# Weight rounding spread over ScalarE and GpSimd, and a new order of work between the attention and the gated layers

### What is the reference?

```python
# x: 16 sequences of 512 tokens, 128 features; 8 query heads, 2 key heads, head size 128
q = (x @ wq).reshape(Bq, Tq, N_KV, N_REP, HEAD_DIM)
k = einsum(x @ wk_down, wk_up); v = einsum(x @ wv_down, wv_up)    # latent size 32 per key head
scores = einsum(q, k) * HEAD_DIM ** (-0.5), causal mask, softmax
x = layernorm(x + einsum(probs, v) @ wo)
h = silu((x @ w1.T) * w1_s) * ((x @ w2.T) * w2_s)                 # 128 -> 512
h = gelu((h @ h1.T) * h1_s)                                       # 512 -> 512
h = gelu((h @ h2.T) * h2_s)                                       # 512 -> 512
x = layernorm(x + (h @ w3.T) * w3_s)                              # 512 -> 128
```

### Which lines change?

The eleven pieces of the later layers' weights are rounded by ScalarE (`ACT.Copy`) and their rests subtracted by GpSimd, each in the order of the steps of sequences 0 and 1; the maxima of the rests stay on VectorE. The first tile is split in the last sequence, chunk 0 of its gates is computed there, and chunk 1 right behind that sequence, ahead of the choice between the two copies, always with three products. The order of ScalarE's work on the first tile changes, and so does TensorE's. The last reciprocal root of the first normalisation is made on VectorE from a bit guess and three Newton steps, spread over the first tile, and the two table loads for it go; the rest of the last squares goes from GpSimd to VectorE.

```diff
                         seq.append((what, -1))
             return seq
 
+        def weights_at(b, k):
+
+            if b == 0 and k in (2, 4, 6):
+                m = (k - 2) // 2
+                return m, (w1_hi[:], w2_hi[:], w3_hi[:].rearrange("p c n -> p (c n)"))[m], (
+                    w1_lo[:], w2_lo[:], w3_lo[:].rearrange("p c n -> p (c n)"))[m], raw_hi[:, m * F:(m + 1) * F]
+            if b == 0 and k in (12, 14, 16, 18):
+                c = (k - 12) // 2
+                return 3 + c, h1_hi[:, c, :], h1_lo[:, c, :], raw_lo[:, c * F:(c + 1) * F]
+            if b == 1 and k in (13, 15, 17, 19):
+                c = (k - 13) // 2
+                return 3 + FC + c, h2_hi[:, c, :], h2_lo[:, c, :], raw_hi[:, c * F:(c + 1) * F]
+            return None
+
         def two_before(t):
             return not isinstance(t, int) or t >= 2
 
...
                 sp.dma_start(x_f[:, 1, :], xT[value(b)]).then_inc(s_x_again, 16)
                 stack_max(b, par, 1)
                 if isinstance(b, int) and b == 1:
-                    sp.wait_ge(s_prep, PREP_RAW)
+                    sp.wait_ge(s_w_lo, 3)
                     sp.dma_start(raw_hi.rearrange("p (c n) -> p c n", c=FC), h2T).then_inc(s_load["h2"], 16)
                 if left:
                     stack(b + 1, 1 - par, 1)
...
                         wait(pool, s_again_hi, b + 1)
                         nc.gpsimd.tensor_tensor(x_lo[:, 1, :], x_f[:, 1, :], x_hi[:, 1, :].bitcast(F32),
                                                 ALU.subtract).then_inc(s_again_lo, 1)
-                    elif what == "st" and k % NK in group_ended:
-                        causal(b, group_ended[k % NK] + NP * (k // NK))
+                    elif what == "st":
+                        if k % NK in group_ended:
+                            causal(b, group_ended[k % NK] + NP * (k // NK))
+                        found = weights_at(b, k - len(item_of[0])) if isinstance(b, int) else None
+                        if found:
+                            m, hi, lo, raw = found
+                            pool.wait_ge(s_w_hi, m + 1)
+                            nc.gpsimd.tensor_tensor(lo, raw, hi.bitcast(F32), ALU.subtract).then_inc(s_w_lo, 1)
 
             causal(0, 0)
             batches(pool, batch)
-            square_rest(NB - 1)
 
 
             def newton(t, n):
...
                 for c in range(FC):
                     if left:
                         a_rest(t + 1, c)
-                    if before and c < NEWTON:
-                        newton(t - 1, c)
+                    if before and c != 2:
+                        newton(t - 1, min(c, 2))
 
             batches(pool, tile)
             for n in range(NEWTON):
...
                     elif what == "po":
                         key_sums(b, k)
                     elif what == "pv":
+                        if isinstance(b, int) and b == NB - 1 and k == NI + 1:
+                            first_gates(0)
                         values(b, par, k)
                     elif what == "q":
                         q_proj(b + k // G, k % G)
...
                 mm(bank_b[:], mean_exact[:], sq_hi[:], start=True, stop=False)
                 mm(bank_b[:], mean_exact[:], sq_lo[:], start=False, stop=True).then_inc(s_var, 1)
 
+            def first_gates(c):
+
+                wait(pe, f_x_lo, 1)
+                wait(pe, *((s_exp, NK * NB) if c else (s_mx, NX * NB)))
+                w = slice(c * P, (c + 1) * P)
+                z1, z2 = (bank_max, bank_s)[c]
+                three(z1[:], w1_hi[:, w], w1_lo[:, w], x_hi[:, 0, :], x_lo[:, 0, :]).then_inc(f_a, 1)
+                three(z2[:], w2_hi[:, w], w2_lo[:, w], x_hi[:, 0, :], x_lo[:, 0, :]).then_inc(f_a, 1)
+
             batches(pe, batch)
+            first_gates(1)
 
 
             bank_d, bank_v = bank_a, bank_b
...
                     turn_back(t - 1)
 
             def mlp():
-                layer_a(0, 0, 0)
-                layer_a(0, 0, 1)
+                layer_a(0, 0, 2)
                 out_proj(NB - 1, (NB - 1) % 2)
-                layer_a(0, 0, 2)
                 layer_a(0, 0, 3)
                 var(NB - 1)
                 batches(pe, tile)
...
                         A(x_hi[:, 1, :], x_f[:, 1, :], ACT.Copy).then_inc(s_again_hi, 1)
                     elif what == "st":
                         exponentials(b, k)
+                        found = weights_at(b, k - len(item_of[0])) if isinstance(b, int) else None
+                        if found:
+                            m, hi, lo, raw = found
+                            act.wait_ge(*((s_load["w123"], 48) if m < 3 else (s_load["h1" if m < 3 + FC else "h2"], 16)))
+                            A(hi, raw, ACT.Copy).then_inc(s_w_hi, 1)
                     elif what == "ln":
                         denominator_ln(b, k)
                     elif what == "den":
...
             act.wait_ge(s_prep, PREP_ALL)
             a_chunk(0, 0)
             a_chunk(0, 1)
+            a_round(0, 0)
+            a_chunk(0, 2)
+            a_round(0, 1)
             first_norm_squares(NB - 1)
+            a_chunk(0, 3)
+            a_round(0, 2)
             first_norm_copy(NB - 1)
-            a_round(0, 0)
-            for c in range(2, FC):
-                a_chunk(0, c)
-                a_round(0, c - 1)
-            a_round(0, FC - 1)
+            a_round(0, 3)
 
             def act_step(t, layer, c, left):
                 if layer == "a":
...
                 if two_before(t):
                     result(t - 2, par)
                 b_chunk(t, FC - 1)
-                if isinstance(t, int) and t == 0:
-
-                    nc.scalar.preload_act_table_set("natural_log_exp_and_others")
-                    first_norm_b(NB - 1)
-                    nc.scalar.preload_act_table_set("gelu_and_others")
                 for layer, c in mlp_order(left):
                     act_step(t, layer, c, left)
                 if not left:
...
                 prep(V.tensor_copy(mean_exact[:], mean_of[:]))
                 assert count[0] == PREP_WVO
 
+            def split_x1(t, par):
+                if isinstance(t, int) and t == 0:
+                    dve.wait_ge(s_x1, 1)
+                    dve.wait_ge(s_k, G * NB)
+                source = x1[:, bass.ds(value(t * T), T)]
+                V.tensor_copy(x_hi[:, par, :], source).then_inc(f_x_hi, 1)
+                wait(dve, f_x_hi, t + 1)
+                V.tensor_tensor(x_lo[:, par, :], source, x_hi[:, par, :].bitcast(F32), ALU.subtract).then_inc(f_x_lo, 1)
+
             def mlp_weights(b, k):
                 if b == 0 and k == 1:
                     attention_output_weights()
-                if b == 0 and k == 2:
-                    dve.wait_ge(s_load["w123"], 48)
-                    dve.wait_ge(s_load["small"], 80)
-                    split_weight(w1_hi[:], w1_lo[:], raw_hi[:, 0:F])
-                if b == 0 and k == 4:
-                    split_weight(w2_hi[:], w2_lo[:], raw_hi[:, F:2 * F])
-                if b == 0 and k == 10:
-                    split_weight(w3_hi[:].rearrange("p c n -> p (c n)"), w3_lo[:].rearrange("p c n -> p (c n)"),
-                                 raw_hi[:, 2 * F:3 * F])
-                    assert count[0] == PREP_RAW
-                if b == 0 and k in (12, 14, 16, 18):
-                    c = (k - 12) // 2
-                    dve.wait_ge(s_load["h1"], 16)
-                    split_weight(h1_hi[:, c, :], h1_lo[:, c, :], raw_lo[:, c * F:(c + 1) * F])
-                if b == 1 and k in (13, 15, 17, 19):
-                    c = (k - 13) // 2
-                    dve.wait_ge(s_load["h2"], 16)
-                    split_weight(h2_hi[:, c, :], h2_lo[:, c, :], raw_hi[:, c * F:(c + 1) * F])
-
                 if b == 1 and k in (2, 3):
+                    dve.wait_ge(s_w_lo, k - 1)
                     lo = (w1_lo, w2_lo)[k - 2]
                     prep(V.tensor_reduce(low_parts[:, k - 2:k - 1], lo[:].bitcast(F32), AX_X, ALU.max,
                                          apply_absolute_value=True))
                 if b == 1 and k in (4, 6, 8, 10) or b == NB - 2 and k in (4, 8, 12, 16):
                     c = k // 4 - 1 if b > 1 else (k - 4) // 2
                     lo, at = (h2_lo, 2 + FC + c) if b > 1 else (h1_lo, 2 + c)
+                    dve.wait_ge(s_w_lo, 2 + at)
                     prep(V.tensor_reduce(low_parts[:, at:at + 1], lo[:, c, :].bitcast(F32), AX_X, ALU.max,
                                          apply_absolute_value=True))
                 if b == 1 and k == 12:
+                    dve.wait_ge(s_w_lo, 3)
                     prep(V.tensor_reduce(low_parts[:, 2 + 2 * FC:3 + 2 * FC],
                                          w3_lo[:].rearrange("p c n -> p (c n)").bitcast(F32), AX_X, ALU.max,
                                          apply_absolute_value=True))
...
                     prep(V.tensor_reduce(has_low[:], low_parts[:], AX_X, ALU.max))
```

(39 more changed lines are left out.)

### What did one profiled run look like?

How to read it: one execution, slowest core, us unless ns; L and a number is a source line. 1 busy time by engine, 2 the same in 40 slices (tenths; PEclk the granted TensorE clock), 3 DMA queues, 4 the chain that set the end, 5 groups by cost and what they waited for, 6 DMA issues and landing times.

```text
span 910.3 us, 17799 instructions
## 1 busy us (share of the span) xinstructions
PE 847.5 (93%) x5058; PEld 570.9 (63%) x5058; DVE 643.3 (71%) x1864; ACT 556.1 (61%) x989; POOL 298.9 (33%) x572
## 2 busy tenths in 40 slices
PE   5888899999999999999999789999999999999994
PEld 4444455656656566655654357777777777777772
DVE  3769977777777777777776235777777777777753
ACT  2134656666666666666666566666666666666662
POOL 1022332333423434234333222333333333333332
PEclk9579999999999999999999888999999999999997
DMA  5332322322323223232221000000000000000000
GB/s 156 76 89 60 103 65 73 87 64 70 86 68 83 68 71 85 68 82 67 72 69 29 3 0 1 13 13 12 12 12 12 12 12 12 12 12 12 12 12 23
DMA packets 30162, 42.81 MB, mean 47 GB/s; under 512 B 9776, under 2 KB 10800, under 8 KB 29872
## 3 DMA queue, kind: packets, MB, share of 16 engines
q1 hardware_dynamic: 28928, 41.98, 17.7%
q10 hardware_dynamic: 1200, 0.41, 0.2%
HBM read 12.48 MB, written 4.19 MB: 18 GB/s over the span
## 4 chain that ended last, share of the span: by engine, by line
PE 52%; issue 28%; POOL 9%; DVE 7%; ACT 2%; DMA 1%; SPq 1%; POOLq 1%; DVEq 0%; ACTq 0%
PE bank_max L569 10%; PE bank_s L601 9%; PE bank_pv L622 8%; PE bank_pv L611 8%; POOL newton_t L474 5%; PE bank_b L670 3%; POOL qs L478 3%; PE bank_pv L691 2%; PE bank_max L573 2%; PE bank_pv L692 2%; PE bank_a L502 1%; PE bank_a L528 1%; PE bank_a L504 1%; PE bank_a L503 1%; DVE mx L1036 1%
## 5 line engine op out<-in xcount | busy, mean ns | idle before, releaser
L835 ACT ACTIVATE probs<-bank_s 128x512 f32<-128x512 f32 (+1 forms) x352 | 183.6, 557 | 151.2 <-PE bank_s L601 149.9
L691 PE MATMUL bank_pv<-qs,h_hi 128*128 128x512 f32 x512 | 206.7, 404 | 13.1 <-POOL qs L478 12.4
L692 PE MATMUL bank_pv<-qs,h_hi 128*128 128x512 f32 x512 | 205.3, 401 | 0.0
L1040 DVE CUSTOM_DVE_ANT_0 bank_max<-bank_max,max_mask 128x384 f32<-128x384 f32 (+1 forms) x256 | 157.8, 637 | 51.5 <-issue 48.0
L569 PE MATMUL bank_max<-ks,qs 96*128 96x256 f32 (+2 forms) x512 | 157.6, 367 | 16.4 <-DVE mx L1036 7.8
L908 ACT ACTIVATE tmp<-bank_pv,sh 128x512 f32<-128x512 f32 x128 | 88.1, 689 | 102.9 <-PE bank_pv L692 101.8
L478 POOL TENSOR_TENSOR qs<-probs,qs 128x512 fp32r<-128x512 f32 x64 | 82.6, 1291 | 206.3 <-ACT qs L903 206.2
L569 PEld LDWEIGHTS bank_max<-ks,qs 96*128 96x128 f32 x512 | 95.9, 199 | 74.7 <-DVE mx L1040 39.5
L601 PE MATMUL bank_s<-qs,ks 98*128 98x512 f32 (+1 forms) x352 | 140.1, 429 | 2.4 <-ACT probs L835 2.2
L441 POOL TENSOR_TENSOR gate<-mean_of 128x1 f32<-128x1 f32 x128 | 26.0, 203 | 339.4 <-ACT probs L835 339.4
L691 PEld LDWEIGHTS bank_pv<-qs,h_hi 128*128 128x128 f32 x512 | 97.7, 191 | 44.6 <-POOL qs L478 21.4
(11 more groups left out here) (176 smaller groups left out, 1384.9 us busy)
## 6 DMA issues: line engine op xcount, KB each, us to landing
qs<-q_hi SPq DMA_DIRECT2D x252, 64.0 KB, 2.0
x_f<-xT_dram SPq DMA_DIRECT2D x32, 256.0 KB, 2.7
qs<-q_lo SPq DMA_DIRECT2D x128, 64.0 KB, 2.0
out_dram<-tmp SPq DMA_DIRECT2D x16, 256.0 KB, 2.0
qs<-nmT SPq DMA_DIRECT2D x64, 8.0 KB, 1.9
tmp<-h1T_dram SPq DMA_DIRECT2D x1, 1024.0 KB, 5.0
tmp<-h2T_dram SPq DMA_DIRECT2D x1, 1024.0 KB, 5.1
tmp<-wqT_dram SPq DMA_DIRECT2D x1, 512.0 KB, 3.4
```

The source lines that it names most:

```text
L691: mm(dst, w_hi, m_hi, start=start, stop=False)
L692: return mm(dst, w_hi, m_lo, start=False, stop=stop)
L835: A(probs_of(j)[:, h:h + n, :], bank_s[k % 2][:, 0:n * width_of[j]].rearrange("p (h t) -> p h t", h=n), ACT.Exp).then_inc(s_exp, 1)
L1040: V.tensor_tensor_reduce(scores, scores, max_mask[:, T - width:T], 1.0, LOWEST, ALU.add, ALU.max, mx[:, at:at + 1]).then_inc(s_mx, 1)
```

### How long did it take before?

| what | value |
|---|---|
| median of three runs | 910.56 us |
| the profiled execution | 912.01 us, span 910.3 us |
| TensorE (PE), matmuls | 847.5 us busy, 93% of the span |
| VectorE (DVE) | 643.3 us, 71% |
| ScalarE (ACT) | 556.1 us, 61% |
| GpSimd (POOL) | 298.9 us, 33% |

### Faster or slower?

Change in run time: -3.1%.

The changed kernel takes 882.35 us (median of three runs, 881.46 to 883.29) against 910.56 us: a ratio of 0.9688, with a 95% interval of 0.9667 to 0.9708.

The account below looks back on a forecast made before the run. VectorE was taken to set the pace of the first two sequences, with TensorE's 10.6 us of idle time as the limit of the gain. Terms of 8 and 6 us off 910.56 us gave 896.5 us, range 888 to 904 us.

Parts of the forecast that it names:

- The Newton order: GpSimd's third Newton step behind the gates' fourth rest in each tile; the prediction had no term for it.
- The first two sequences: Start of the kernel, read over 50 to 120 us: VectorE sets the pace, about 14.6 us leave it, 8 us won.
- TensorE's 10.6 us of idle time: From 50 to 120 us, TensorE's idle time, taken as all there was to win there.
- what ScalarE and GpSimd would give back: First two sequences: both engines are on the way to the masked probabilities and return some gain; no separate size.
- The passage: Way from the last sequence to the later layers, 505 to 550 us: 6 us won together.
- The delay of the last scores: Last sequence: gates computed inside it delay its scores by about 1.3 us, already counted.
- The last rest of the first tile's gates: At 530.52 us, 1.28 us long: early gates and ScalarE's new order bring it forward by about 3 us.
- The root: First tile: table loads and root leave ScalarE's chain, 3.9 us; its first step precedes VectorE's gate products, so 2 us counted.
- The forecast's 1 us for the low clock: 505 to 550 us, granted clock 0.81: shorter gaps give back about 1 us of the low clock.
- The side on which it might have ended slower: First two sequences: eleven GpSimd rests ahead of its masks delay TensorE by 14 us, ending at 918.6 us; slower 0.04.

Follow-up runs that it names:

- The new passage alone: The kernel before with early gates, ScalarE's new order, and the last squares' rest and last root on VectorE; weights and Newton order as before: 907.56 us, ratio 0.9956.

### Why was the prediction wrong?

The direction was right, and the time was not: 896.5 us was forecast, within 888 to 904 us, and 882.35 us was measured. The gain has two main causes of nearly equal size. VectorE no longer splits the later layers' weights in the first two sequences: with this part alone the kernel took 896.71 us, 13.9 us less. And the third Newton step of a tile's second normalisation no longer stands on GpSimd ahead of the fourth rest of the gates: with that one line alone the kernel took 897.93 us, 12.7 us less. The new passage alone gave 3.0 us (907.56 us).

**The Newton order, forecast at nothing: the step that failed most.** The sum had a term for the first two sequences and one for the passage; the steady tiles were taken as unchanged, and the moved Newton step was not priced. It stood in the diff as one line, and the profile of the kernel before had it: the chain that ended last gave `newton_t` on GpSimd 5% of the span, the page's row of layer b's and c's matmuls had 12.4 us of TensorE's idle time that ended with a rest on GpSimd, and from 600 to 880 us TensorE was busy 269.52 of 280 us, about 0.8 us idle in each tile. GpSimd looked idle at 33% of the span, but within a tile its work comes in one run, from 662.05 to 671.20 us in one of them, and its end is what TensorE's next layer b waits for. Moving the step behind the rest takes these waits away (10.5 us from 600 to 880 us), and steady tiles follow each other at 21.64 us instead of 22.48 us, each the mean of 11 tiles.

**The first two sequences, forecast at 8 us: the mechanism right, the size too small.** VectorE sets the pace there, as said. Two parts of the term were wrong. It took TensorE's 10.6 us of idle time from 50 to 120 us as all there was to win. From the copy of the first sequence's values to that of the fourth's, the kernel before takes 110.85 us in its trace and the one with the weights alone 95.44 us, 15.4 us less (13.9 us by the medians of whole runs). TensorE's idle time there falls by 9.0 us (19.11 to 10.10), and its busy time by 6.4 us (91.74 to 85.34): the matmuls themselves took less time, and the granted clock from 50 to 120 us was 0.99 instead of 0.92. How much of that second part the weights cause is not shown. In the changed kernel the two parts are 9.5 and 3.6 us, at 0.95, and with the Newton order alone, which leaves this stretch as it was, the busy time is 90.56 us, at 0.95 too. And it took off a part for what ScalarE and GpSimd would give back; that did not come. With the weights alone TensorE waited 0.3 us for GpSimd's masks in the first 130 us. The test of dose agrees: with only the roundings moved, 6.91 us of VectorE's work, the kernel took 903.1 us, 7.5 us less; with the rests on GpSimd as well it took 896.71 us. In both, each microsecond taken from VectorE came off the time about whole (7.5 us for 6.91 us, 13.9 us for about 14.6 us).

**The passage, forecast at 6 us, gave 3.0 us.** The delay of the last scores by the gates computed early was counted at 1.3 us and is seen: the changed kernel is 13.6 us ahead at the copy of the last sequence's values, and 12.2 us at TensorE's last product with them (513.25 to 501.01 us). Two terms were mis-sized. The last rest of the first tile's gates was to come about 3 us sooner; its lead is 15.4 us (530.52 to 515.12 us), 1.8 us beyond the 13.6 us. The root was the larger miss. Only its first part, ahead of the gate products, was counted. Its nine Newton operations stand further on in VectorE's order, between the second tile's gates and layer c, and so the fourth rest of these gates came late and TensorE waited 2.69 us for it, then ran at the low clock from about 541.4 to 545 us (granted 0.53, and 1.00 from 545 to 549 us). With these nine operations left out, the kernel took 877.31 us, some 4 to 5 us less; in the traces, 4.2 us of that lie between the copy of the last sequence's values and the first tile's sum. So the root and the rest of the first tile won 1.4 us behind the gates (16.8 us of lead less 15.4 us), and would have won 5.7 us without these operations: the table loads taken out of ScalarE's chain were a gain, and most of it was given back on VectorE in the same tile. The forecast's 1 us for the low clock is not separated by any run, nor are the early gates from ScalarE's new order.

**The side on which it might have ended slower** was that GpSimd's rests hold up its masks by their full 1.28 us each. The rests did take 1.28 us each (as at 66.76 us), and with the weights alone TensorE's waits for the masks were 0.3 us in all in the first 130 us: GpSimd's idle time of the first sequences was real slack, where that of the tiles was not.

### What carries over to other kernels?

The share of an engine's busy time says nothing about slack inside a period: read one steady period in the timeline, find the run of work that the next period waits for, and look for anything in that run which nobody needs yet. A change of one line in a loop body is priced first, since it is paid for every period; here 0.8 us in each of 15 tiles, 12.7 us in all with that line alone, was worth about as much as 14.6 us of VectorE's work moved to other engines (13.9 us). Where an engine sets the pace, count its own time as the gain, not the idle time of the engine that waits: here 10.6 us of idle time were counted on, and 13.9 us were won.

### What did the runs show of the hardware?

VectorE and GpSimd lengthened each other here. In the first tile of the changed kernel, a root step, a rest on VectorE and a rest on GpSimd meet (timeline):

```profile
534.53 1.84 POOL L498 TENSOR_TENSOR qs<-probs,qs 128x512 fp32r<-128x512 f32 x1 [1.31 <-ACT qs L935]
534.54 0.69 DVE L1253 SCALAR_TENSOR_TENSOR rstd<-rden,rstd 128x512 f32<-128x512 f32 x1
535.14 1.78 DVE L1206 TENSOR_TENSOR ks<-tmp,q_hi 128x512 fp32r<-128x512 f32 x1
```

Without the root's steps, the same rests do not meet, and take 1.30 and 0.69 us:

```profile
534.03 1.30 POOL L498 TENSOR_TENSOR qs<-probs,qs 128x512 fp32r<-128x512 f32 x1 [1.30 <-ACT qs L935]
```

```profile
532.89 0.69 DVE L1206 TENSOR_TENSOR ks<-tmp,q_hi 128x512 fp32r<-128x512 f32 x1 [0.49 <-ACT q_hi L942]
```

The numbers fit operations that take turns, to within 0.2 us: GpSimd's is longer by 0.54 us, where the root step had 0.70 us left to run, and VectorE's then by 1.09 us, where GpSimd's had 1.23 us left. The Trainium skill, SBUF — State Buffer, "Who interferes with whom", says that a VectorE instruction with two SBUF inputs contends with a GpSimd instruction that reads SBUF; the page's "Summary: rules for kernel authors" adds that the second to issue is blocked until the first finishes. The trace agrees that one is held up by the other, by these 0.54 and 1.09 us; starts 0.01 us apart do not tell which of the first two was issued first. It adds to what nine operations on VectorE cost here: they delayed GpSimd's rests as well as their own engine.

A change of ScalarE's table cost 1.28 us in the kernel before, at 541.38 and at 544.04 us, and the operation behind the first load began at 542.67 us, 0.01 us after its end. The Trainium skill, ScalarE: Activation LUTs, "What ACT_TABLE_LOAD costs", gives about 1283 ns for the load, and the trace agrees; its further 1380 ns for each switch is not seen here.
